# Routed experts of a four-layer kernel: chunks of 64 rows, eight a step, weights as the moving operand

**Trace summary.** How to read it: one execution, slowest core, us unless ns; L and a number is a source line. 1 busy time by engine, 2 the same in 40 slices (tenths; PEclk the granted TensorE clock), 3 DMA queues, 4 the chain that set the end, 5 groups by cost and what they waited for, 6 DMA issues and landing times. The chain is left out here.

```text
span 1101.4 us, 20566 instructions
## 1 busy us (share of the span) xinstructions
PE 958.1 (87%) x6315; PEld 783.5 (71%) x6315; DVE 649.6 (59%) x2103; ACT 342.9 (31%) x1035; POOL 462.9 (42%) x509
## 2 busy tenths in 40 slices
PE   6657999999999999999999988745999999999676
PEld 5545777877877877877877856634888888888464
DVE  3476357667667667766767655563455555555356
ACT  1025345345345345344344254100111111111233
POOL 0155124047047147146146163233465566666612
PEclk9778899999999999999999989867999999999889
DMA  9389197231221321321311410017978787878286
GB/s 364 103 220 219 53 267 126 64 73 50 75 60 49 81 58 44 88 50 44 92 39 45 102 44 30 21 47 267 387 243 302 253 292 237 290 226 309 83 313 222
DMA packets 102916, 163.27 MB, mean 148 GB/s; under 512 B 26864, under 2 KB 77008, under 8 KB 100432
## 3 DMA queue, kind: packets, MB, share of 16 engines
q1 hardware_dynamic: 85536, 113.57, 35.7%
q0 software_dynamic: 12288, 33.96, 8.2%
q10 hardware_dynamic: 5040, 15.10, 3.9%
HBM read 139.32 MB, written 61.87 MB: 183 GB/s over the span
## 5 line engine op out<-in xcount | busy, mean ns | idle before, releaser
L580 POOL TENSOR_TENSOR prob<-prob,rec 128x512 f32<-128x512 f32 x96 | 101.1, 1054 | 78.5 <-DVE rec L1365 77.6
L1086 ACT ACTIVATE prob<-bank,nmx 128x128 f32<-128x128 f32 (+1 forms) x256 | 104.8, 428 | 58.1 <-DVE nmx L1359 57.3
L1359 DVE TENSOR_REDUCE nmx<-bank 128x2 f32<-128x512 f32 (+1 forms) x96 | 65.4, 687 | 67.0 <-PE bank L789 59.5
L608 POOL DMA_INDIRECT x_rows<-x_copy,desti x84 | 87.1, 1037 | 15.7 <-issue 15.7
L1079 ACT ACTIVATE probT<-bank 128x512 f32<-128x512 f32 x96 | 57.4, 598 | 73.7 <-PE bank L678 72.7
L595 POOL TENSOR_TENSOR products<-z,products 128x512 bf16<-128x512 f32 x8 | 9.2, 1153 | 146.6 <-ACT products L1067 146.6
L849 PE MATMUL bank<-h2T,w_up 128*128 128x256 f32 x256 | 66.4, 382 | 0.0
L851 PE MATMUL bank<-h2T,w_in 128*128 128x256 f32 x256 | 65.7, 379 | 0.0
L678 PE MATMUL bank<-cst,prob 128*128 128x128 f32 x384 | 60.0, 280 | 4.6 <-ACT probT L1079 4.3
L911 PE MATMUL bank<-x3T,sh_gu 128*128 128x256 f32 (+1 forms) x192 | 50.1, 406 | 10.1 <-DVE sact L1480 8.1
L862 PE MATMUL bank<-w_down,actT 128*128 128x256 f32 x256 | 56.6, 379 | 0.0
(11 more groups left out here) (386 smaller groups left out, 2455.8 us busy)
## 6 DMA issues: line engine op xcount, KB each, us to landing
w_in<-in_e_w SPq DMA_DIRECT2D x20, 448.0 KB
w_up<-in_e_w SPq DMA_DIRECT2D x20, 448.0 KB
w_down<-in_e_w SPq DMA_DIRECT2D x20, 448.0 KB
products<-in_e_w SPq DMA_DIRECT2D x20, 448.0 KB
prob<-in_e_w SPq DMA_DIRECT2D x20, 448.0 KB
probT<-in_e_w SPq DMA_DIRECT2D x20, 448.0 KB
actT<-in_e_w SPq DMA_DIRECT2D x20, 448.0 KB
x_rows<-sgt SPq DMA_DIRECT2D x1, 8320.0 KB, 28.8
```

The costliest lines, as they stand in the source:

```text
L580: pool.tensor_tensor(p, p, r, ALU.mult).then_inc(S["b_scaled"], 1)
L608: pool.indirect_dma_start(x_rows, bass.IndirectOffsetOnAxis(ap=desti[:, n:n + 1].bitcast(U32), axis=0), rows[:, n // TOPK, :], None).then_ ...
L1086: i = act.activation(prob[:, u % PROBS, h * w:(h + 1) * w], psum(u % 2, h * w, (h + 1) * w), ACT.Exp, bias=nmx[:, u, h:h + 1], accum_out=s ...
L1359: dve.tensor_reduce(nmx[:, u, 0:512 // w], bank[:, u % 2, :].rearrange("p (h k) -> p h k", k=w), AX, ALU.max, negate=True).then_inc(S["b_m ...
```

**Timings so far.**

| | us |
|---|---|
| time, median of 3 runs (lowest to highest) | 1101.93 (1101.74 to 1102.37) |
| the profiled execution, its own time | 1103.26 |
| its span in the trace | 1101.4 |
| PE busy in the span | 958.1 |
| DVE busy | 649.6 |
| ACT busy | 342.9 |
| POOL busy | 462.9 |

**Task.**

```python
E, I, K = (64, 176, 6)
router_logits = x @ gate_w.T
probs = jax.nn.softmax(router_logits, axis=-1)
topk_w, topk_idx = jax.lax.top_k(probs, K)
topk_w = topk_w / jnp.sum(topk_w, axis=-1, keepdims=True)
combine = jnp.sum(jax.nn.one_hot(topk_idx, E, dtype=x.dtype) * topk_w[..., None], axis=1)
h = jax.nn.silu(jnp.einsum('th,eih->tei', x, experts_w1))
y = jnp.einsum('tei,ehi->teh', h, experts_w2)
routed_out = jnp.einsum('teh,te->th', y, combine)
...
return (routed_out + shared_out).reshape(orig_shape)
```

**Patch.**

- A chunk has 64 rows, so there are 64 + (12288 - 64) // 64 + 1 = 256 chunks. Eight make a step, and there are 32 steps. A tile of 128 partitions holds the rows of two chunks, which may belong to two experts.
- `inner`: the 64 turned rows of a chunk are the stationary operand, in column half 0 or 1 of the array, and `w1` (176 columns) moves. The result has rows on partitions, so after SiLU it is turned back (`turn_hidden`, six 128x128 tiles a step) and copied out by VectorE. `outer` has 64 stationary rows a chunk too.
- Weights have 16 buffers as before, which is now two steps of eight, each with a semaphore for its first and second four. Rows have buffers for four steps.
- TensorE's parts of one turn of the loop belong to the same step; only the turning of rows is a step ahead, in two pieces between the other parts.
- ScalarE issues the row loads, eight of 64 rows a step, and SyncE the weight loads, eight conditional ones a step.
- The filler rows that are written to `x_rows` at the start are 64 and not 128 an expert, and the region behind them is halved too.

The diff, cut to its core:

```diff
-CHUNKS = E_N + (PAIRS - E_N) // P + 1
+R = P // 2
+CHUNKS = E_N + (PAIRS - E_N) // R + 1
...
-QUADS = CHUNKS // 4
+STEPS = CHUNKS // 8
 IA, IB = 128, I_N - 128
-WW = KT * (IA + 64) + 2 * D
-CAP = P + NB * L
-SPARE = CHUNKS - PAIRS // P
-X_ROWS = E_N * CAP + (SPARE + 1) * P
+WW = KT * I_N + 2 * D
+CAP = R + NB * L
...
-RING = STREAMS // 4
+RING = 4
+SLOTS = STREAMS // 8
...
-        xc_row = [t[:, 0, :] for t in ring(STREAMS, P, 1, XW)]
-        xcT, hs, yc = ring(4, P, 2 * KT, P), ring(4, P, 3, P), ring(4, P, 2, D)
+        xc_row = [t[:, 0, :] for t in ring(4 * RING, P, 1, XW)]
+        xcT, hs, hT, yc = ring(4, P, 2 * KT, P), ring(4, P, 3, P), ring(4, P, 3, P), ring(4, P, 2, D)
...
-        def quad_values(eng, c, k, most):
-
-            at = slice(4 * c.no + 2 * P * k, 4 * c.no + 2 * P * k + 4) if isinstance(c.no, int) else bass.ds(c.no * 4 + 2 * P * k, 4)
+        def half_values(eng, c, k, half, most):
+
+            at = 2 * P * k + 4 * half
+            at = slice(8 * c.no + at, 8 * c.no + at + 4) if isinstance(c.no, int) else bass.ds(c.no * 8 + at, 4)
...
-            def load_rows(c):
-                s = c.slot(RING)
-                rows = quad_values(sp, c, 1, X_ROWS - P)
-                need(sp, "m_xT", 2 * (c.no - (RING - 1)))
-                need(sp, "m_ids", c.no - (RING - 1))
-                for n, row in enumerate(rows):
-                    sp.dma_start(xc_row[4 * s + n], x_rows[bass.ds(row, P), :]).then_inc(S[f"m_x{s}"], 16)
-
             def load_weights(c):
-                s = c.slot(RING)
-                experts = quad_values(sp, c, 0, E_N)
-                need(sp, "m_y", 2 * (c.no - (RING - 1)))
-                for n, e in enumerate(experts):
-                    sp.dma_start(w_all[4 * s + n], d["e_w"][bass.ds(e, 1)].rearrange("o p c -> p (o c)"), cond=e < E_N
-                                 ).then_inc(S[f"m_w{s}"], 16)
-
-            def load(c):
-                load_rows(c)
-                load_weights(c)
-
-            for n in range(2):
-                load_weights(Quad(0, n))
-            sp.wait_ge(S["d_scat"], 16 * TT * TOPK * NB)
-            for n in range(2):
-                load_rows(Quad(0, n))
-            quad_loop(sp, [load], begin=2)
+                s = c.slot(SLOTS)
+                need(sp, "m_y", c.no - (SLOTS - 1))
+                for half, name in enumerate("ab"):
+                    for n, e in enumerate(half_values(sp, c, 0, half, E_N)):
+                        sp.dma_start(w_all[8 * s + 4 * half + n], d["e_w"][bass.ds(e, 1)].rearrange("o p c -> p (o c)"), cond=e < E_N
+                                     ).then_inc(S[f"m_w{s}{name}"], 16)
+
+            step_loop(sp, [load_weights])
...
-            quad_loop(pool, [None, None, spread])
+                for n in range(4):
+                    s, at = c.slot(2), 4 * c.slot(RING) + n
+                    pool.indirect_dma_start(y_rows, bass.IndirectOffsetOnAxis(ap=ids[:, at:at + 1].bitcast(U32), axis=0),
+                                            yc[2 * s + n % 2][:, n // 2, :], None).then_inc(S[f"m_st{s}"], 16)
+
+            step_loop(pool, [None, spread])
...
-            def turn_rows(c):
-                pe.wait_ge(S[f"m_x{c.slot(RING)}"], c.before(RING) * 64 + 64)
+            def turn_rows(c, j):
+                if j == 0:
+                    pe.wait_ge(S[f"m_x{c.slot(RING)}"], c.before(RING) * 128 + 128)
+                need(pe, "m_xT_out", 2 * c.no + j - 1)
+                for a in range(2):
+                    row = xc_row[4 * c.slot(RING) + 2 * j + a]
+                    for kt in range(KT):
+                        at = (a * KT + kt) * P
+                        t = turn(psum(j, at, at + P), row[:, kt * P:(kt + 1) * P])
+                t.then_inc(S["m_xT"], 1)
+
+            def inner(c, j):
+                s, n = c.slot(SLOTS), 2 * c.slot(2) + j
+                pe.wait_ge(S[f"m_w{s}{'ab'[j]}"], c.before(SLOTS) * 64 + 64)
+                pe.wait_ge(S["m_xT_out"], 2 * c.no + j + 1)
+                need(pe, "m_hs", 2 * c.no + j - 1)
+                for a in range(2):
+                    for kt in range(KT):
+                        for half in range(2):
+                            h = half * R
+                            mm = pe.matmul(bank[h:h + R, 2 + j, a * I_N:(a + 1) * I_N], xcT[n][:, a * KT + kt, h:h + R],
+                                           w1[8 * s + 4 * j + 2 * a + half][:, kt, :], start=(kt == 0), stop=(kt == KT - 1))
+                mm.then_inc(S["m_h"], 1)
+
+            def turn_hidden(c, j):
+                n = 2 * c.slot(2) + j
+                pe.wait_ge(S["m_hs"], 2 * c.no + j + 1)
+                need(pe, "m_hT_out", 2 * c.no + j - 1)
+                for a in range(2):
+                    turn(psum(4 + j, a * P, (a + 1) * P), hs[n][:, a, :])
+                turn(psum(4 + j, 2 * P, 3 * P), hs[n][:, 2, :]).then_inc(S["m_hT"], 1)
+
+            def outer(c):
+                s = c.slot(SLOTS)
                 for j in range(2):
-                    s = 2 * c.slot(RING) + j
-                    need(pe, "m_xT_out", 2 * c.no + j - 1)
-                    for h in range(2):
-                        for kt in range(KT):
-                            at = (h * KT + kt) * P
-                            t = turn(psum(j, at, at + P), xc_row[2 * s + h][:, kt * P:(kt + 1) * P])
-                    t.then_inc(S["m_xT"], 1)
-
-            def inner(c):
-                pe.wait_ge(S[f"m_w{c.slot(RING)}"], c.before(RING) * 64 + 64)
+                    pe.wait_ge(S["m_xT_out"], 1)
+                    pe.wait_ge(S["m_hT_out"], 2 * c.no + j + 1)
+                    if j == 0:
+                        need(pe, "m_y_out", 2 * c.no)
+                    for a in range(2):
+                        for half in range(2):
+                            h, rows = half * R, slice(a * R, a * R + IB)
+                            pe.matmul(bank[h:h + R, 6 + a, j * D:(j + 1) * D], hT[2 * c.slot(2) + j][rows, 2, h:h + R],
+                                      w2b[8 * s + 4 * j + 2 * a + half][rows, :], start=(j == 0), stop=False, skip_group_check=True)
                 for j in range(2):
-                    s, n = 2 * c.slot(RING) + j, 2 * c.slot(2) + j
-                    pe.wait_ge(S["m_xT_out"], 2 * c.no + j + 1)
-                    need(pe, "m_hs", 2 * c.no + j - 1)
-                    for h in range(2):
-                        for kt in range(KT):
-                            pe.matmul(psum(2 + j, h * P, (h + 1) * P), w1[2 * s + h][:, kt, 0:IA], xcT[n][:, h * KT + kt, :],
-                                      start=(kt == 0), stop=(kt == KT - 1))
+                    for a in range(2):
+                        for half in range(2):
+                            h = half * R
+                            mm = pe.matmul(bank[h:h + R, 6 + a, j * D:(j + 1) * D], hT[2 * c.slot(2) + j][:, a, h:h + R],
+                                           w2a[8 * s + 4 * j + 2 * a + half], start=False, stop=True, skip_group_check=True)
+                mm.then_inc(S["m_y"], 1)
+
+            def begin(c):
+                if first(c.no):
+                    for j in range(2):
+                        turn_rows(c, j)
+
+            def whole(c):
+                following = None if isinstance(c.no, int) and c.no == STEPS - 1 else Step(c.i, c.off + 1)
                 for j in range(2):
-                    s, n = 2 * c.slot(RING) + j, 2 * c.slot(2) + j
-                    for kt in range(KT):
-                        for h in range(2):
-                            mm = pe.matmul(bank[h * 64:(h + 1) * 64, 2 + j, 2 * P:3 * P], w1[2 * s + h][:, kt, IA:IA + 64],
-                                           xcT[n][:, h * KT + kt, :], start=(kt == 0), stop=(kt == KT - 1))
-                    mm.then_inc(S["m_h"], 1)
-
-            def outer(c):
+                    inner(c, j)
+                if following:
+                    turn_rows(following, 0)
                 for j in range(2):
-                    s, n = 2 * c.slot(RING) + j, 2 * c.slot(2) + j
-                    pe.wait_ge(S["m_hs"], 2 * c.no + j + 1)
-                    need(pe, "m_y_out", 2 * c.no + j - 1)
-                    for h in range(2):
-                        rows = slice(h * 64, h * 64 + IB)
-                        pe.matmul(psum(4 + 2 * j + h, 0, D), hs[n][rows, 2, :], w2b[2 * s + h][rows, :], start=True, stop=False)
-                for j in range(2):
-                    s, n = 2 * c.slot(RING) + j, 2 * c.slot(2) + j
-                    for h in range(2):
-                        mm = pe.matmul(psum(4 + 2 * j + h, 0, D), hs[n][:, h, :], w2a[2 * s + h], start=False, stop=True)
-                    mm.then_inc(S["m_y"], 1)
-
-            quad_loop(pe, [turn_rows, inner, outer])
+                    turn_hidden(c, j)
+                if following:
+                    turn_rows(following, 1)
+                outer(c)
+
+            step_loop(pe, [begin, whole])
...
+            def load_rows(c):
```

(181 more changed lines are left out.)

**Predicted.** The prediction took TensorE to bound the routed experts. TensorE's work 27 us less, against 8 us for waiting steps and 2 us at the start, left a 17 us gain: 1085 us, range 1063 to 1110.

**After the run.** The edit saved 0.69% of the run time.

The changed kernel takes 1094.35 us (median of 10 runs, 1090.65 to 1100.98), the kernel before 1102.22 us (11 runs, 1100.85 to 1104.36) beside it. The ratio is 0.9931, 95% interval 0.9912 to 0.9949: 7.9 us faster. The profiled execution took 1091.03 us, with a span of 1089.2 us.

A forecast was written before the change was run, and what follows sets the result against it.

The forecast's parts named there:

- TensorE's work: Routed experts: 32 steps of 7.5 us, 240 us, replace 40 quads of 6.67 us, 267 us; 27 us less.
- 8 us for late weights: Routed experts: steps wait since a load starts only when the step two before has ended; 8 us allowed.
- 2 us at the start: Start of the routed experts: 16 weight loads compete with the first rows; 2 us allowed.
- The mechanism: TensorE multiplications: two column halves run side by side; eight outer ones in quarters take 1.06 us if four go together, else 1.9.
- A step's parts: TensorE in one step: inner and outer multiplications and fourteen turns (1.54 us) sum to 7.2 to 8.0 us.
- hand-overs: Passing results through ScalarE and VectorE within a step; included in the 7.5 us set for a step.
- The inner part: A step's 16 inner multiplications of 176 columns in column halves: 2.8 us at most, some 2.65.
- one step to land: Weight loads: the time a load has after the step two before has ended; a ground for the 8 us.
- mean share of 0.80: DMA engines in the steady part: 0.80 busy, given as a ground for the 8 us of waiting steps.
- The strongest way to a slower end: Late weights or ScalarE's eight row loads delaying SiLU stretch steps; at 8.8 us, 1117 us in all; slower had chance 0.22.

**Why the prediction was right or wrong.**

The direction was right (faster, chance 0.74) and the measured 1094.35 us lies in the range of 1063 to 1110 us, but the gain was forecast as 17 us and is 7.9. The forecast was a sum: TensorE's work 27 us less, 8 us for late weights, 2 us at the start. The step that failed is the 8 us for late weights, which cost 24 us. The terms miss by more than the sum: TensorE's work fell by 14 us more than forecast and so hid most of the 16 us by which late weights were set too low. That these two nearly cancel is luck.

- **TensorE's work, forecast to fall by 27 us, fell by 41.** The mechanism was right: column halves run side by side, and the eight multiplications in quarters of the array take 1.02 to 1.17 us, as four together would, while eight in column halves take 1.88 us. A step's parts were summed to 7.2 to 8.0 us and set at 7.5 with hand-overs. An undisturbed step takes 7.05 us, 32 of them 225.6 us against 266.8 us for 40 quads. The inner part took 2.39 us for the estimated 2.65, and the hand-overs hide behind the turning of the next rows: with the later weights' transfer cut, TensorE waited for ScalarE 0.5 us in all from 780 us on. TensorE: Matmul & The Clock Gate, a page of the Trainium skill, says in its section Why this matters for your kernels that tiling by rows and by columns composes for tiles that are small in both. The 1.02 to 1.17 us agree.
- **Late weights, allowed 8 us, cost 24. This is the main cause of the small gain.** With the transfer of all later weights cut to 32 of 864 columns and every issue and wait kept, the kernel took 1068.61 us, 25.7 us less, and the stretch from first SiLU to last multiplication fell from 250.2 to 226.0 us. Of this stretch's 24.2 us, 19.3 are more idle time of TensorE and some 3 are two stretches of 3.4 us in which the granted clock was 0.50 of full speed, each right after a wait of about 2 us; the prediction had no term for the clock. The reasoning behind the 8 us was that a load "has one step to land". But the eight conditional loads of a step are issued one after another, the last 4.6 us after the buffers are free, and the one at that place that made TensorE wait 3.2 us took 6.65 us to land: 11.3 us together, against a step of 7.05 us and the 1.2 us of `inner` that come before the second four. With SyncE's reading of the table moved ahead of its wait, about 1 us of issue saved, the kernel took 1085.59 us, 8.8 us less. The issue time was in the rows read, as 0.34 us for one load, and was counted for ScalarE but not for SyncE's eight.
- The DMA engines' mean share of 0.80 was given as a ground for the 8 us. It was 0.79 between 800 and 1000 us in both kernels, without waits before and with 16.3 us of TensorE's time idle after; so here the mean did not tell whether one load lands in time. The Trainium skill, in DMA: Bandwidth & Descriptors, in its section Issuing engines are not separate DMA queues, says that issuing from several engines saves only the sequencer's time, usually small beside the transfer. For one load the trace agrees (0.33 us of issue beside 6.65 us to landing); for the last of a group of eight, with its table reads and register work, 4.6 us stand beside the 6.65, and that is not small.
- **The start, allowed 2 us.** The first rows are turned 7.4 us later than before (772.28 for 764.92 us), behind 16 whole weights. With those cut to 32 columns the first turn came at 764.42 us. With the same whole weights in front another version had it at 775.16 us, so one profile fixes it to some 3 us only. ScalarE issues 24 row loads before its first SiLU, which no term had; that became the next bound once the first weights were cut, with 5.4 us of waiting. Neither the cut of the first weights (1093.63 us) nor that cut with the first rows issued by SyncE (1092.95 us) moved the time clearly, so what the start costs is not settled.
- **Not forecast: the end of the program is 4.8 us shorter** in the profiled pair. From the first gather load of the last loop to the end it is 1101.4 - 1045.69 = 55.7 us before and 1089.2 - 1037.08 = 52.1 us after. The change does not touch this loop. The same stretch took 52.4 to 54.5 us in the profiles of five variants of the changed kernel, and 55.3 us in the kernel before with one turn less of lead, so part of the difference is spread between executions. No run isolates the rest.
- The strongest way to a slower end was said to be that late weights, or ScalarE's issue of row loads, stretch a step to 8.8 us. Late weights did, at a smaller size: (250.2 - 225.6) / 32 = 0.8 us a step over the undisturbed 7.05 us. ScalarE's row loads did next to nothing from 780 us on: TensorE waited 0.5 us for ScalarE.

**What to carry to other kernels.**

When buffers for the same memory are cut in fewer, larger turns, work out the lead of each load as a time line: when the buffer is free, when the last load of the group is issued by its queue, how long it takes to land at this load, and when it is used. Add the issue time of the whole group, and compare with the shortest step, not with the mean share of the DMA engines. Reading tables ahead of the wait that guards the buffers is a small edit that gave 8.8 us here, about as much again as the whole change (7.9 us). A short wait can cost more than its length: after two of them the next multiplications ran at half the clock.

**What the runs showed of the hardware that was not expected.**

- A conditional load that is skipped (as read from its short record) still takes 0.07 to 0.08 us of SyncE's queue beside 0.34 us for a taken one. With the register work around it the next load comes 0.4 us later, as at 896.47, 896.87 and 897.26 us in the changed kernel.
- Two idle times of TensorE of 2.03 and 1.92 us were each followed by 3.4 us at a granted clock of 0.50; one of 3.2 us was not.
- A row load of 64 rows took ScalarE's queue 0.48 to 0.49 us, one of 128 rows SyncE's 0.34 us; when SyncE issued the 64-row loads of the first steps, one took it 0.47 us too. Halving the rows did not make the issue cheaper.
- Multiplications of 48 x 64 stationary tiles in the four quarters of the array, with four different moving operands, ran four at a time: eight of 256 columns in 1.02 to 1.17 us, where eight with 128 x 64 stationary tiles take 1.88 us.
